# Other addresses in SBUF for the operands of the expert stage's products

## The chip, the core and the metric

The kernel runs on one core of a Trainium2 chip. The metric is the device time of one execution in microseconds.

## The reference, cut to what matters

```python
# x (50000, 256) f32, 25000 edges sorted by dst; 8 experts, w1 (8, 256, 1024), w2 (8, 1024, 256)
x = x + segment_sum_by_src_row(f16(layernorm(x))[dst] * f16(edge_weight))   # graph part
h = layernorm(x)
idx = argmax(softmax(h @ gate_w + gate_b))         # one expert per token, capacity 7813
hmid = relu(einsum("ecd,edf->ecf", buf, w1) + b1)  # buf: the tokens of each expert
y    = einsum("ecf,efd->ecd", hmid, w2) + b2
x = x + nan_to_num(y[token] * prob)
```

## The kernel before

Three stages run one after the other: the edges (gather, matmul sums, scatter-add), the routing of tokens to queues in HBM, and the experts. The expert stage takes units of 512 tokens (128x256 rows, four at a time). Each operand of a product is split into a high and a low fp32r part, so that every product is three matmuls. Per unit TensorE does 48 matmuls of 512 columns into `u_H` (first product), 8 transposes into `u_T`, and 96 matmuls of 256 columns into `u_Y` (second product), in program order. ScalarE makes `hm` and `hhi` from `u_H`, VectorE makes `hlo` and finishes `y`, GpSimd splits the next expert's weights and scatters the rows of the result. All buffers are placed one behind the other in SBUF, in the order in which the code asks for them.

Of the kernel before, what the change touches and what calls it, by code (L numbers as in the profile page):

```python
# [24 lines left out]
F32 = mybir.dt.float32  # L25
F32R = mybir.dt.float32r
# [4 lines left out]
P = 128  # L31
# [2 lines left out]
EPS = 1e-5  # L34
CAPACITY_FACTOR = 1.25
FLAG = float(1 << 20)


MEAN, RSTD, TOKEN, LOGIT = 256, 257, 258, 259
# [33 lines left out]
def edge_and_constants(nc, ctx, t):  # L73
# [75 lines left out]
    with nc.Block() as block:  # L149

        @block.sync
        def _(sp):
# [6 lines left out]
            def load(i, r):  # L159
# [10 lines left out]
                if isinstance(i, int) and i == 0 and r >= INPUTS - 1:  # L170

                    if r == INPUTS - 1:
# [7 lines left out]
            w1, w2, raw = t["w1"], t["w2"], t["raw"]  # L180
            WF = raw.shape[1] // 2
            sp.dma_start(raw[:, 0:WF].rearrange("p (k f) -> p k f", k=w1.shape[1] // P),
                         w1[0].rearrange("(k p) f -> p k f", p=P)).then_inc(weights_loaded, 16)
            sp.dma_start(raw[:, WF:2 * WF].rearrange("p (k d) -> p k d", k=w2.shape[1] // P),
                         w2[0].rearrange("(k p) d -> p k d", p=P)).then_inc(weights_loaded, 16)
# [197 lines left out]
def route_tokens(nc, ctx, t):  # L383
# [97 lines left out]
    with nc.Block() as block:  # L481
# [149 lines left out]
        def _(v):  # L631
# [96 lines left out]
            def slot(i, r, n):  # L728
# [16 lines left out]
                v.wait_ge(step_b, n.now())  # L745
                v.scalar_tensor_tensor(out=where[:], in0=kept[:], scalar=-FLAG, in1=where[:],
                                       op0=ALU.mult, op1=ALU.add).then_inc(step_b, n.inc())
                v.wait_ge(step_b, n.now())
                v.tensor_scalar(slot_i[:, r, :], where[:], FLAG, None, ALU.add).then_inc(slot_ready, 1)
                assert n.n == PER_B - CHOICE, n.n  # L750
# [61 lines left out]
def run_experts(nc, ctx, t):  # L812
# [11 lines left out]
    E, D, F = w1.shape  # L824
    N = out.shape[0]
    W = slots.shape[1]
    QUEUE, UNIT, UMAX = t["QUEUE"], t["UNIT"], t["UMAX"]
    KD, KF = D // P, F // P
    SUB = UNIT // P
    WF = KD * F  # L830
    assert KF * D == WF and E >= 6 and E % 2 == 0
    BLANK = UNIT + UNIT // 2
    HUGE = 1e4

    def sb(name, shape, dt):
        return ctx.enter_context(nc.sbuf_tensor(name, shape, dt))
# [2 lines left out]
        return ctx.enter_context(nc.semaphore(name))  # L839

    raw, whi, wlo = t["raw"], t["whi"], t["wlo"]
    b1r = sb("b1r", [E * KF, P], F32)
    b1c = sb("b1c", [P, E * KF], F32)
    b1e = sb("b1e", [P, KF], F32)
# [3 lines left out]
    blank = sb("blank", [P, BLANK // P, W], F32)  # L848
    scales = sb("scales", [P, SUB, 2], F32)
    token = sb("u_token", [P, SUB], I32)  # L850
    hn = sb("hn", [P, SUB, D], F32)
    xhi = sb("xhi", [P, KD, UNIT], F32R)
    xlo = sb("xlo", [P, KD, UNIT], F32R)
    hm = sb("hm", [P, KF, UNIT], F32)
    hhi = sb("hhi", [P, KF, UNIT], F32R)
    hlo = sb("hlo", [P, KF, UNIT], F32R)
    ex = sb("ex", [P, SUB, E], F32)
    total = sb("total", [P, SUB], F32)
    prob = sb("prob", [P, SUB], F32)
# [41 lines left out]
    w1_at = lambda w, b, k, f: w[:, b, k * F + f * P:k * F + (f + 1) * P]  # L901
    w2_at = lambda w, b, f: w[:, b, WF + f * D:WF + (f + 1) * D]

# [291 lines left out]
def build_program(nc, x, src, dst, edge_weight, gate_w, gate_b, w1, b1, w2, b2, out):  # L1195
    N, D = x.shape
    E = gate_w.shape[1]
    C = max(1, math.ceil(CAPACITY_FACTOR * N / E))
    UNIT = 4 * P
    UMAX = -(-C // UNIT)  # L1200
    QUEUE = (UMAX + 1) * UNIT
    W = LOGIT + E
    AGG = -(-(N + STEP) // (16 * P)) * (16 * P)
    t = dict(x=x, src=src, dst=dst, weight=edge_weight, gate_w=gate_w, gate_b=gate_b, w1=w1, b1=b1,
             w2=w2, b2=b2, out=out, C=C, QUEUE=QUEUE, UNIT=UNIT, UMAX=UMAX)
    t["agg"] = nc.dram_tensor("agg", (AGG, D), F16, kind="Internal").ap()
    t["slots"] = nc.dram_tensor("slots", (E * QUEUE, W), F32, kind="Internal").ap()
    with ExitStack() as outer:
        t["ident"] = outer.enter_context(nc.sbuf_tensor("ident", [P, P], F32))
        t["before"] = outer.enter_context(nc.sbuf_tensor("before", [P, P], F16))  # L1210
        t["ones"] = outer.enter_context(nc.sbuf_tensor("ones", [P, P], F16))
        t["eps"] = outer.enter_context(nc.sbuf_tensor("eps", [P, 1], F32))
        for name, n in (("first_unit", E + 1), ("first_row", E), ("first_blank", E),
                        ("half_unit", E), ("half_row", E)):
            t[name] = outer.enter_context(nc.sbuf_tensor(name, [1, n], I32))
        WF = w1.shape[1] * w1.shape[2] // P
        t["raw"] = outer.enter_context(nc.sbuf_tensor("raw", [P, 2 * WF], F32))
        with ExitStack() as ctx:
            edge_and_constants(nc, ctx, t)

        t["whi"] = outer.enter_context(nc.sbuf_tensor("whi", [P, 2, 2 * WF], F32R))
        t["wlo"] = outer.enter_context(nc.sbuf_tensor("wlo", [P, 2, 2 * WF], F32R))
        for phase in (route_tokens, run_experts):
            with ExitStack() as ctx:
                phase(nc, ctx, t)
# [22 lines left out]
```

## Time and profile before

| What | Value |
|---|---|
| Time, median of 3 runs | 3414.77 us (3408.41 to 3419.37) |
| Profiled execution's own time | 3414.81 us |
| Its span | 3413.0 us |
| PE busy | 2826.0 us (83%) |
| DVE busy | 2298.1 us (67%) |
| ACT busy | 1532.5 us (45%) |
| POOL busy | 1522.1 us (45%) |
| Chain that ended last: PE on `u_Y` | 28% of the span |
| Chain that ended last: PE on `u_H` | 27% of the span |
| 1900 to 2300 us: PE, DVE, ACT busy | 391.12, 290.33, 206.44 us of 400 |
| 1900 to 2300 us: matmuls, granted clock, DMA share | 2602, 0.99, 0.17 |

The span is the stretch from the first to the last instruction of the profiled execution. The granted clock is that of TensorE, as a share of its full speed. Busy times overlap between engines. The start of an instruction in the timeline less the start of the one before it on the same engine is the cadence; the modelled duration of a matmul is longer, as matmuls are pipelined.

### The profile page before, as it was taken

How to read it: one execution, taken by the hardware profiler on the slowest of the kernel's cores; microseconds unless marked ns; L12 is line 12 of the kernel's file. 1: busy time of each engine (PE TensorE's matmuls, PEld its weight loads, DVE VectorE, ACT ScalarE, POOL GpSimd, SP SyncE). 2: the span in 40 equal slices, each digit the busy share in tenths (PEclk: the TensorE clock that was granted, in tenths of full speed). 3: DMA queues.
4: the chain of work that ended last, by engine and by line, in shares of the span. 5: the costliest groups of instructions: out<-in, count | busy, mean ns of one | idle time of the engine just before them, and what ended most of it. 6: DMA issues, size and time to landing. Idle time of an engine off the chain costs nothing.

```text
span 3413.0 us, 59897 instructions
## 1 busy us (share of the span) xinstructions
PE 2826.0 (83%) x18806; PEld 2603.1 (76%) x18807; DVE 2298.1 (67%) x5841; ACT 1532.5 (45%) x2638; POOL 1522.1 (45%) x1183
## 2 busy tenths in 40 slices
PE   5633434278888994999999999899999999999998
PEld 4523423278888883998988999898999889998987
DVE  7644543377777774677777776777766776677676
ACT  3321211155555552554554554454544554554553
POOL 6788888657777773223222222323222232223122
PEclk9766666655555556999999999999999999999999
DMA  9544444399999973112111111211211111111111
GB/s 382 148 71 78 73 78 89 44 301 312 304 305 291 286 238 115 50 60 68 47 58 62 50 46 52 70 53 53 66 42 50 60 59 49 50 59 45 39 48 46
DMA packets 306537, 375.33 MB, mean 110 GB/s; under 512 B 34903, under 2 KB 266868, under 8 KB 303136
## 3 DMA queue, kind: packets, MB, share of 16 engines
q1 hardware_dynamic: 228736, 229.26, 21.8%
q0 software_dynamic: 77728, 145.22, 15.4%
q8 instruction: 31, 0.51, 0.1%
q14 instruction: 42, 0.34, 0.0%
HBM read 185.97 MB, written 196.46 MB: 112 GB/s over the span
## 4 chain that ended last, share of the span: by engine, by line
PE 57%; issue 2%; DVE 2%; DMA 0%; SPq 0%; DVEq 0%; ACT 0%; POOL 0%; ACTq 0%; POOLq 0%
PE u_Y L1187 28%; PE u_H L1173 27%; PE u_T L1155 2%; DVE y L1111 0%; DVE yo L1130 0%; DVE yo L1127 0%; DVE y L1116 0%; DMA slots<-blank 0%; DVE low L1121 0%; DVE yo L1125 0%; DMA u_pay<-slots 0%; DVE hlo L1098 0%; POOL out_x L1012 0%; DVE hn L1079 0%; DVEq L1097 0%
## 5 line engine op out<-in xcount | busy, mean ns | idle before, releaser
L1012 POOL DMA_INDIRECT out_x<-yo,u_token x348 | 436.9, 1255 | 1512.8 <-DVE yo L1132 1431.1
L1187 PE MATMUL u_Y<-whi,hhi 128*128 128x256 f32 x2784 | 785.0, 282 | 42.0 <-issue 26.2
L1187 PE MATMUL u_Y<-wlo,hhi 128*128 128x256 f32 x2784 | 776.3, 279 | 0.0
L1187 PE MATMUL u_Y<-whi,hlo 128*128 128x256 f32 x2784 | 775.7, 279 | 0.0
L1047 ACT ACTIVATE hm<-u_H,b1e 128x512 f32<-128x512 f32 (+1 forms) x736 | 489.7, 665 | 587.5 <-PE u_H L1173 576.7
L1173 PE MATMUL u_H<-xhi,whi 128*128 128x512 f32 (+1 forms) x1472 | 563.5, 383 | 12.6 <-issue 10.7
L1187 PEld LDWEIGHTS u_Y<-whi,hhi 128*128 128x128 f32 x2784 | 529.8, 190 | 44.8 <-issue 27.1
L1173 PE MATMUL u_H<-xhi,wlo 128*128 128x512 f32 (+1 forms) x1472 | 562.2, 382 | 0.0
L1173 PE MATMUL u_H<-xlo,whi 128*128 128x512 f32 (+1 forms) x1472 | 560.1, 380 | 0.0
L1187 PEld LDWEIGHTS u_Y<-wlo,hhi 128*128 128x128 f32 x2784 | 530.2, 190 | 0.0
L1187 PEld LDWEIGHTS u_Y<-whi,hlo 128*128 128x128 f32 x2784 | 529.8, 190 | 0.0
L540 POOL DMA_INDIRECT slots<-pay,slot_i x392 | 456.3, 1164 | 160.7 <-issue 123.3
L1098 DVE TENSOR_TENSOR hlo<-hm,hhi 128x512 fp32r<-128x512 f32 (+1 forms) x736 | 500.5, 749 | 19.2 <-ACT hhi L1051 16.2
L1111 DVE TENSOR_TENSOR y<-u_Y,b2e 128x256 f32<-128x256 f32 x348 | 123.7, 416 | 498.2 <-PE u_Y L1187 498.2
L1051 ACT ACTIVATE hhi<-hm 128x512 fp32r<-128x512 f32 (+1 forms) x736 | 448.5, 609 | 23.3
L226 POOL DMA_INDIRECT agg<-sums,target x200 | 327.7, 1638 | 66.7 <-issue 60.0
L605 PEld LDWEIGHTS ps_L<-gw,hT 128*128 128x128 f32 x1568 | 350.3, 332 | 0.1
L605 PE MATMUL ps_L<-gw,hT 128*128 128x8 f32 x1568 | 342.4, 352 | 0.0
L367 PE MATMUL ps_cnt<-ones,earlier 128*128 128x1 f16 x200 | 31.2, 168 | 362.8 <-DVE earlier L335 362.8
L1173 PEld LDWEIGHTS u_H<-xhi,whi 128*128 128x128 f32 x1472 | 277.2, 188 | 69.3 <-issue 12.2
L1173 PEld LDWEIGHTS u_H<-xlo,whi 128*128 128x128 f32 x1472 | 277.4, 188 | 53.9
L1173 PEld LDWEIGHTS u_H<-xhi,wlo 128*128 128x128 f32 x1472 | 277.6, 189 | 50.2
(137 smaller groups left out, 3890.9 us busy)
## 6 DMA issues: line engine op xcount, KB each, us to landing
u_pay<-slots SPq DMA_DIRECT2D x94, 534.0 KB
xt<-in_x SPq DMA_DIRECT2D x49, 1024.0 KB, 10.1
out_x<-pay SPq DMA_DIRECT2D x49, 1024.0 KB, 5.9
agg<-zeros SPq DMA_DIRECT2D x25, 1024.0 KB
at<-agg SPq DMA_DIRECT2D x49, 512.0 KB, 12.2
raw<-in_L_ffn_w POOLq DMA_DIRECT2D x14, 1024.0 KB, 6.5
src_row<-in_src SPq DMA_DIRECT2D x25, 512.0 KB, 4.7
slots<-blank SPq DMA_DIRECT2D x8, 801.0 KB, 5.1
```

Of the source, the lines that this page charges most:

```text
L226: pool.indirect_dma_start(out=agg[:, :], out_offset=bass.IndirectOffsetOnAxis(ap=target[:, r, c:c + 1], axis=0), in_=sums[:, r, c, :], in_ ...
L367: last = pe.matmul(ps_cnt[:, c:c + 1], earlier[:, h, c, :], ones[:, 0:1], start=(c == 0), stop=True)
L540: pool.indirect_dma_start(out=slots[:, :], out_offset=bass.IndirectOffsetOnAxis(ap=slot_i[:, r, g:g + 1], axis=0), in_=pay[:, r, g, :], in ...
L605: last = pe.matmul(logits[:, g, :], hT[:, g * KD + kd, :], gw[:, kd, :], start=(kd == 0), stop=(kd == KD - 1))
L1012: pool.indirect_dma_start(out=out[:, :], out_offset=bass.IndirectOffsetOnAxis(ap=token[:, s:s + 1], axis=0), in_=yo[:, s, :], in_offset=No ...
L1047: act.activation(hm[:, f, cols], ps_H[:, f % 2, cols], ACT.Relu, bias=b1e[:, f:f + 1])\
L1051: act.activation(hhi[:, f, cols], hm[:, f, cols], ACT.Copy).then_inc(hhi_ready, 1)
L1098: v.tensor_tensor(hlo[:, f, cols], hm[:, f, cols], hhi[:, f, cols].bitcast(F32), ALU.subtract)\
L1111: last = v.tensor_tensor(y[:, s, :], ps_Y[:, s, 0:D], b2e[:], ALU.add)
L1155: last = pe.transpose(ps_T[:, k, s * P:(s + 1) * P], hn[:, s, k * P:(k + 1) * P], ident[:])
L1173: last = pe.matmul(ps_H[:, f % 2, cols], w1_at(w, buf, k, f), a[:, k, cols], start=(j == 0), stop=(j == len(passes) - 1))
L1187: last = pe.matmul(ps_Y[:, s, 0:D], a[:, f, rows], w2_at(w, buf, f), start=(f == 0 and j == 0), stop=(f == KF - 1 and j == 2))
```

## The change

Two unused buffers are put in at the front of SBUF: one of 128 bytes per partition ahead of all else, one of 288 bytes ahead of `raw`. In the expert stage the buffers `hn`, `xhi`, `xlo`, `hm`, `hhi` and `hlo` are asked for first instead of behind the small ones. No instruction and no order of instructions is changed; all addresses behind the first buffer change, in every stage.

```diff
+LINE, PAD = 128, 288
@@ run_experts
     raw, whi, wlo = t["raw"], t["whi"], t["wlo"]
+    hn = sb("hn", [P, SUB, D], F32)
+    xhi = sb("xhi", [P, KD, UNIT], F32R)
+    xlo = sb("xlo", [P, KD, UNIT], F32R)
+    hm = sb("hm", [P, KF, UNIT], F32)
+    hhi = sb("hhi", [P, KF, UNIT], F32R)
+    hlo = sb("hlo", [P, KF, UNIT], F32R)
     b1r = sb("b1r", [E * KF, P], F32)
     b1c = sb("b1c", [P, E * KF], F32)
     b1e = sb("b1e", [P, KF], F32)
...
     token = sb("u_token", [P, SUB], I32)
-    hn = sb("hn", [P, SUB, D], F32)
-    xhi = sb("xhi", [P, KD, UNIT], F32R)
-    xlo = sb("xlo", [P, KD, UNIT], F32R)
-    hm = sb("hm", [P, KF, UNIT], F32)
-    hhi = sb("hhi", [P, KF, UNIT], F32R)
-    hlo = sb("hlo", [P, KF, UNIT], F32R)
     ex = sb("ex", [P, SUB, E], F32)
@@ build_program
     with ExitStack() as outer:
+        outer.enter_context(nc.sbuf_tensor("line_start", [P, LINE // 4], F32))
         t["ident"] = outer.enter_context(nc.sbuf_tensor("ident", [P, P], F32))
...
             t[name] = outer.enter_context(nc.sbuf_tensor(name, [1, n], I32))
+        outer.enter_context(nc.sbuf_tensor("line_end", [P, PAD // 4], F32))
         WF = w1.shape[1] * w1.shape[2] // P
         t["raw"] = outer.enter_context(nc.sbuf_tensor("raw", [P, 2 * WF], F32))
```

## Rows read from the trace of the kernel before

**Rows 1.** Costliest groups, whole span: line engine op, out<-in, count, busy, mean, idle before.

```profile
L1187 PE MATMUL u_Y<-whi,hhi 128*128 128x256 f32 x2784 | 785.0, 282 | 42.0 <-issue 26.2
...
L1173 PE MATMUL u_H<-xhi,whi 128*128 128x512 f32 (+1 forms) x1472 | 563.5, 383 | 12.6 <-issue 10.7
```

**Rows 2.** Timeline of TensorE, one unit: start us, duration us, instruction.

```profile
2387.44 0.41 PE L1187 MATMUL u_Y<-wlo,hhi 128*128 128x256 f32 x1
...
2392.13 0.41 PE L1187 MATMUL u_Y<-whi,hlo 128*128 128x256 f32 x1
...
2394.11 0.39 PE L1173 MATMUL u_H<-xhi,whi 128*128 128x512 f32 x1
...
2403.49 0.39 PE L1173 MATMUL u_H<-xhi,wlo 128*128 128x512 f32 x1
...
2404.72 0.28 PE L1187 MATMUL u_Y<-wlo,hhi 128*128 128x256 f32 x1
...
2410.85 0.28 PE L1187 MATMUL u_Y<-wlo,hhi 128*128 128x256 f32 x1
```

## The prediction

> TensorE bounds the expert stage, more than half of the span: it is busy for 391 of 400 us there, so its cadence sets the end, and only the cadence can change, since the change moves addresses alone. The groups hold about 3 x 2784 matmuls of 256 columns and 3 x 1472 of mostly 512 [rows 1].
>
> [...]
## The result, and the profile after

| | before | after |
|---|---|---|
| Time, median (8 runs each) | 3416.78 us | 3449.89 us |
| Ratio after to before | | 1.0099 (1.0088 to 1.0110) |
| Span of the profiled execution | 3413.0 us | 3449.3 us |
| `u_Y` matmuls, sum of the steps from start to start | 1006.0 us | 1048.8 us |
| `u_H` matmuls, the same sum | 970.5 us | 964.3 us |

The change makes the kernel 1.0% slower. The two sums are worked out from the timelines of TensorE, whose starts are printed to 0.01 us: each matmul is given the time until the next one starts. The second product takes 42.8 us more and the first 6.2 us less, together +36.6 us. The spans differ by 36.3 us. So the whole loss lies in these two products. The sums hold pauses too. The steps of `u_Y` under 160 ns, those at the full clock (granted clock 1.00) without a wait, come to 920.4 us before and 972.0 us after, +51.6 us. All its longer steps, at the slow clock or with a pause, come to 85.6 and 76.8 us. Among them are five pauses of 5.1 to 6.1 us before and four of 5.2 to 5.4 us after. So the cadence alone costs more than the kernel lost, and one pause fewer hides part of it. The experiments below have such pauses too, four or five of them in the two kernels that lose nothing and four or six in the two that lose as much as this one.

From the page of the kernel after: the chain by line, then the costliest groups that answer to [rows 1], with the weight load beside them.

```profile
PE u_Y L1188 29%; PE u_H L1174 26%; PE u_T L1156 2%; DVE y L1112 0%; DVE yo L1131 0%; DVE yo L1128 0%; DVE y L1117 0%; DMA slots<-blank 0%; DVE low L1122 0%; DVE yo L1126 0%; DMA u_pay<-slots 0%; DVE hlo L1099 0%; ACT hm L1048 0%; POOL out_x L1013 0%; DVE hn L1080 0%
...
L1188 PE MATMUL u_Y<-whi,hhi 128*128 128x256 f32 x2784 | 802.6, 288 | 35.8 <-issue 20.2
...
L1174 PE MATMUL u_H<-xhi,whi 128*128 128x512 f32 (+1 forms) x1472 | 564.5, 384 | 11.5 <-issue 8.8
L1188 PEld LDWEIGHTS u_Y<-whi,hhi 128*128 128x128 f32 x2784 | 540.5, 194 | 38.4 <-issue 20.9
```

The `u_Y` group is 17.6 us busier (785.0 in [rows 1]) with the same count, while the group of `u_H` hardly moves. The idle time ahead of it went down, so no new wait is at work.

Timeline of TensorE after the change, the lines that answer to [rows 2]: the slow clock just after a stall, then a unit's second product at full clock, then a first product.

```profile
2407.63 0.41 PE L1188 MATMUL u_Y<-wlo,hhi 128*128 128x256 f32 x1
...
2412.11 0.41 PE L1188 MATMUL u_Y<-wlo,hhi 128*128 128x256 f32 x1
...
2424.37 0.28 PE L1188 MATMUL u_Y<-wlo,hhi 128*128 128x256 f32 x1
...
2435.64 0.28 PE L1188 MATMUL u_Y<-whi,hlo 128*128 128x256 f32 x1
2435.76 0.40 PE L1174 MATMUL u_H<-xhi,whi 128*128 128x512 f32 x1
...
2446.44 0.39 PE L1174 MATMUL u_H<-xhi,wlo 128*128 128x512 f32 x1
```

At the slow clock (granted clock 0.50 in this stretch, as in the one of [rows 2]) 21 steps make 213.3 ns each; before they made 213.2. At full clock (granted clock 1.00) the second product's 94 steps make 119.9 ns, against 113.5 ns in [rows 2]. The first product's 47 steps make 227.2 ns, against 228.8. The modelled duration in the second column (0.28 us) doesn't show this: the starts must be subtracted.

The start of the expert stage has 512 columns at the slow clock (granted clock 0.50) in both kernels, the kernel before:

```profile
1333.01 0.63 PE L1173 MATMUL u_H<-xlo,whi 128*128 128x512 f32 x1
...
1338.13 0.54 PE L1173 MATMUL u_H<-xlo,whi 128*128 128x512 f32 x1
```

The same in the kernel after:

```profile
1332.99 0.63 PE L1174 MATMUL u_H<-xlo,whi 128*128 128x512 f32 x1
...
1336.83 0.57 PE L1174 MATMUL u_H<-xlo,whi 128*128 128x512 f32 x1
```

12 steps before and 9 after make 426.7 ns each. Half of the slow-clock step, 106.6 ns for 256 columns and 213.3 ns for 512, is an estimate of what the step would be at twice the granted clock if it went with the clock alone. What a full-clock step takes over it is called the excess here: for 256 columns 6.9 ns before, about a sixteenth, and 13.3 ns after, an eighth; for 512 columns 15.5 and 13.9 ns.

The other engines in that same second product: VectorE's last instruction in it and its next one (start, duration, instruction, idle time before and what ended it), ScalarE's last, and TensorE's timeline from there on.

```profile
2429.09 0.16 DVE L1107 RECIPROCAL prob<-total 128x4 f32<-128x4 f32 x1
2435.96 1.42 DVE L1112 TENSOR_TENSOR y<-u_Y,b2e 128x256 f32<-128x256 f32 x4 [6.71 <-PE u_Y L1188]
2429.46 0.23 ACT L1043 ACTIVATE ex<-u_pay 128x32 f32 x1 [3.63 <-issue]
2429.76 0.28 PE L1188 MATMUL u_Y<-wlo,hhi 128*128 128x256 f32 x1
```

The busy times of the stretch behind ScalarE's last instruction (us: PE, PEld, DVE, ACT, POOL; then clock, DMA share, GB/s):

```profile
2429.70:2435.64 5.94, 5.94 (x52) 5.94 (x51) 0.00 (x0) 0.00 (x0) 0.00 (x0) 1.00 0.00 0
```

For 5.9 us, more than half of the product, VectorE, ScalarE and GpSimd do nothing and the DMA share is 0.00. The 49 steps from 2429.76 to 2435.64 us make 120.0 ns there, as in the rest. So neither another engine's accesses nor a DMA's set this cadence.

The second product is not the only place with matmuls of 256 columns. Ten units of the stage are half units of 256 tokens, and in them the first product has 256 columns too, with the weights loaded and the activations streaming. The first such product, kernel before:

```profile
1540.16 0.28 PE L1173 MATMUL u_H<-xhi,whi 128*128 128x256 f32 x1
...
1541.40 0.28 PE L1173 MATMUL u_H<-xhi,wlo 128*128 128x256 f32 x1
```

The same in the kernel after:

```profile
1544.46 0.28 PE L1174 MATMUL u_H<-xhi,whi 128*128 128x256 f32 x1
...
1545.78 0.28 PE L1174 MATMUL u_H<-xhi,wlo 128*128 128x256 f32 x1
```

These first 11 steps, ahead of the product's first wait, make 113 ns before and 120 ns after, the values of the second product. So there 256 columns cost the same whichever of the two operands is the loaded one.

The stages ahead, by the busy times of stretches (us: PE, PEld, DVE, ACT, POOL; then clock, DMA share, GB/s), kernel before:

```profile
0.00:1400.00 1400.00, 875.51 (x5727) 820.13 (x5729) 850.35 (x3100) 523.42 (x1025) 1009.15 (x821) 0.62 0.67 191
1400.00:2000.00 600.00, 584.40 (x3891) 533.58 (x3890) 433.33 (x815) 308.26 (x489) 153.51 (x107) 0.99 0.17 55
```

The same stretches of the kernel after:

```profile
0.00:1400.00 1400.00, 874.80 (x5720) 818.88 (x5722) 849.64 (x3100) 523.19 (x1025) 1007.99 (x821) 0.61 0.67 191
1400.00:2000.00 600.00, 584.77 (x3835) 537.99 (x3834) 423.69 (x796) 299.11 (x475) 152.34 (x106) 0.99 0.16 54
```

Up to 1400 us the two kernels get equally far (5727 and 5720 matmuls), though all addresses moved, and the first matmul of the expert stage starts at 1332.5 us before and at 1332.4 us after. From 1400 to 2000 us TensorE is equally busy at the same clock, but does 3835 matmuls instead of 3891: the same engine at work all the time, with longer steps.

### The profile page after: what moved, and what is told of

Its sections match the earlier page's. It is cut to its first block, busy times and chain, and to the rows that moved or that the text cites. A ratio compares the mean times of both kernels' runs of the same rounds, so it can differ in the third digit from the quotient of the medians.

```text
span 3449.3 us, 59897 instructions
## 1 busy us (share of the span) xinstructions
PE 2868.9 (83%) x18806; PEld 2651.7 (77%) x18807; DVE 2296.2 (67%) x5841; ACT 1531.8 (44%) x2638; POOL 1520.9 (44%) x1183
## 4 chain that ended last, share of the span: by engine, by line
PE 57%; issue 2%; DVE 2%; DMA 0%; ACT 0%; SPq 0%; DVEq 0%; POOL 0%; ACTq 0%; POOLq 0%
PE u_Y L1188 29%; PE u_H L1174 26%; PE u_T L1156 2%; DVE y L1112 0%; DVE yo L1131 0%; DVE yo L1128 0%; DVE y L1117 0%; DMA slots<-blank 0%; DVE low L1122 0%; DVE yo L1126 0%; DMA u_pay<-slots 0%; DVE hlo L1099 0%; ACT hm L1048 0%; POOL out_x L1013 0%; DVE hn L1080 0%
## 5 line engine op out<-in xcount | busy, mean ns | idle before, releaser
L1188 PE MATMUL u_Y<-whi,hhi 128*128 128x256 f32 x2784 | 802.6, 288 | 35.8 <-issue 20.2
L1188 PE MATMUL u_Y<-wlo,hhi 128*128 128x256 f32 x2784 | 794.0, 285 | 0.0
L1188 PE MATMUL u_Y<-whi,hlo 128*128 128x256 f32 x2784 | 793.7, 285 | 0.0
L1188 PEld LDWEIGHTS u_Y<-whi,hhi 128*128 128x128 f32 x2784 | 540.5, 194 | 38.4 <-issue 20.9
L1188 PEld LDWEIGHTS u_Y<-wlo,hhi 128*128 128x128 f32 x2784 | 541.2, 194 | 0.0
L1188 PEld LDWEIGHTS u_Y<-whi,hlo 128*128 128x128 f32 x2784 | 540.6, 194 | 0.0
L1099 DVE TENSOR_TENSOR hlo<-hm,hhi 128x512 fp32r<-128x512 f32 (+1 forms) x736 | 490.9, 737 | 19.1 <-ACT hhi L1052 12.6
```

The lines of the kernel that those rows point to most:

```text
L1099: v.tensor_tensor(hlo[:, f, cols], hm[:, f, cols], hhi[:, f, cols].bitcast(F32), ALU.subtract)\
L1188: last = pe.matmul(ps_Y[:, s, 0:D], a[:, f, rows], w2_at(w, buf, f), start=(f == 0 and j == 0), stop=(f == KF - 1 and j == 2))
```

## The experiments

The built programs give the start of each buffer in a partition. What the experiments vary is the distance between the weights (`whi`, `wlo`) and the activations (`xhi`, `xlo`, `hhi`, `hlo`). In the first product the weights are what is loaded into the array and the activations stream. In the second it is the other way round. The remainders below are those modulo 256 bytes; slices inside a buffer start at multiples of 512 bytes, so the distance of any two slices has the same remainder.

| Kernel | weights at | activations at | distance | `hhi` starts at |
|---|---|---|---|---|
| before | 96 | 160 | 64 | 161952 |
| after | 0 | 0 | 0 | 128768 |
| empty buffers only | 0 | 64 | 64 | 162368 |
| new order only | 96 | 96 | 0 | 128352 |
| after, 64 bytes ahead of `hn` | 0 | 64 | 64 | 128832 |
| before, 192 bytes ahead of `hn` | 96 | 96 | 0 | 162144 |

Theory A: the distance counts. Theory B: each operand's own start counts. Theory C: the place in SBUF counts. The first four runs separate them.

### The empty buffers alone

```diff
+        outer.enter_context(nc.sbuf_tensor("line_start", [P, LINE // 4], F32))
...
+        outer.enter_context(nc.sbuf_tensor("line_end", [P, PAD // 4], F32))
```

> The two empty buffers alone, order of allocation as before: the weights (whi, wlo) start at 0 past a multiple of 256 bytes, the activations (hhi, hlo, xhi, xlo) at 64, all at multiples of 64; the distance between them modulo 256 is 64 and the activations sit high in SBUF (hhi at 162368), both as before the change. Theory A (what counts is the distance between the start of the operand that is loaded as weights and of the one that streams, modulo 256 bytes or more): the cadence of the second product stays at 113.5 ns and the time at 3417 us. Theory B (each operand's own start counts, and a multiple of 64 is the bad case): 120 ns as after the change, about 3450 us. Theory C (the place in SBUF counts, hhi near 162000 or near 128000): 113.5 ns and 3417 us.

Measured: 3413.62 us, ratio to before 0.9999 (0.9987 to 1.0011). Timeline of TensorE, one second product, 94 steps of 113.5 ns:

```profile
2447.00 0.28 PE L1188 MATMUL u_Y<-wlo,hhi 128*128 128x256 f32 x1
...
2457.67 0.28 PE L1188 MATMUL u_Y<-whi,hlo 128*128 128x256 f32 x1
```

All matmul operands now start at multiples of 64, which changes nothing. Theory B falls: an operand's own start at such a multiple neither costs nor saves.

### The new order alone

The diff of the change in the expert stage, without the two empty buffers.

> The new order alone, without the two empty buffers: weights and activations all start 96 bytes past a multiple of 256, so the distance modulo 256 is 0 and hhi is at 128352, both as after the change, but each start is 32 past a multiple of 64 as before. Theory A (distance): 120 ns in the second product, about 3450 us. Theory B (own start): 113.5 ns and 3417 us. Theory C (place in SBUF): 120 ns, 3450 us.

Measured: 3457.18 us, ratio 1.0123 (1.0102 to 1.0145). The same view, 94 steps of 119.9 ns:

```profile
2446.58 0.28 PE L1188 MATMUL u_Y<-wlo,hhi 128*128 128x256 f32 x1
...
2457.85 0.28 PE L1188 MATMUL u_Y<-whi,hlo 128*128 128x256 f32 x1
```

The loss is there in full with every start 32 bytes off a multiple of 64. Theories A and C stand. The kernel takes 7 us more than with the whole change. This is not the cadence: the steps of `u_Y` under 160 ns come to 969.1 us here (972.0 with the whole change). Its pauses and slow-clock steps take 93.6 us (76.8 there), with six pauses of over 5 us.

### The changed kernel with 64 bytes ahead of `hn`

```diff
+    gap = sb("gap", [P, 16], F32)
     hn = sb("hn", [P, SUB, D], F32)
```

> The changed kernel with 64 empty bytes ahead of hn: weights at 0, activations at 64 past a multiple of 256, all multiples of 64, distance 64 as before the change, hhi at 128832 as after it. Theory A (distance): 113.5 ns in the second product, 3417 us. Theory B (own start): 120 ns, 3450 us. Theory C (place): 120 ns, 3450 us.

Measured: 3415.36 us, ratio 1.0006 (0.9996 to 1.0016). One second product, 94 steps of 113.4 ns:

```profile
2445.62 0.28 PE L1189 MATMUL u_Y<-wlo,hhi 128*128 128x256 f32 x1
...
2456.28 0.28 PE L1189 MATMUL u_Y<-whi,hlo 128*128 128x256 f32 x1
```

64 bytes take back the whole loss, with the buffers still in the new order and the new place. Theory C falls.

### The kernel of before with 192 bytes ahead of `hn`

```diff
+    gap = sb("gap", [P, 48], F32)
     hn = sb("hn", [P, SUB, D], F32)
```

> The kernel of before with 192 empty bytes ahead of hn: weights and activations both 96 past a multiple of 256, distance 0 as after the change, hhi at 162144 as before it. Theory A (distance): 120 ns in the second product, about 3450 us. Theory B (own start): 113.5 ns, 3417 us. Theory C (place): 113.5 ns, 3417 us.

Measured: 3457.20 us, ratio 1.0126 (1.0105 to 1.0148). One second product, 94 steps of 119.9 ns:

```profile
2437.84 0.28 PE L1188 MATMUL u_Y<-wlo,hhi 128*128 128x256 f32 x1
...
2449.11 0.28 PE L1188 MATMUL u_Y<-whi,hlo 128*128 128x256 f32 x1
```

The loss can be made in the old order and the old place by the distance alone. Theory A held in all four. The three kernels at distance 0 have it modulo 512 as well. Those at distance 64 have 320 modulo 512 in the order of before and 64 in the changed kernel with the gap, with the same step; so these two distances, 256 bytes apart, behave alike.

### 64 bytes between `hm` and `hhi`

```diff
     hm = sb("hm", [P, KF, UNIT], F32)
+    gap = sb("gap", [P, 16], F32)
     hhi = sb("hhi", [P, KF, UNIT], F32R)
```

> The changed kernel with 64 empty bytes between hm and hhi: only hhi and hlo (loaded as weights in the second product) move to 64 past a multiple of 256, and what lies behind them; hn, xhi, xlo and hm stay at 0 beside the weights whi and wlo at 0. Theory A in its narrow form (the distance between the two operands of one and the same product counts, weight load against stream inside TensorE): the second product goes back to 113.5 ns and saves 8352 x 6.5 ns = 54 us, the first stays at 227.2 ns; the time is about 3396 to 3412 us. Rival D (the activations as a whole, with what ScalarE and VectorE read and write, or hn and xhi, must be off the weights): the second product stays near 120 ns and the time near 3450 us.

Measured: 3426.75 us, ratio 1.0041 (1.0029 to 1.0054). Timeline of TensorE over two units: second product, first product, second product.

```profile
2427.56 0.28 PE L1189 MATMUL u_Y<-wlo,hhi 128*128 128x256 f32 x1
...
2438.22 0.28 PE L1189 MATMUL u_Y<-whi,hlo 128*128 128x256 f32 x1
2438.34 0.40 PE L1175 MATMUL u_H<-xhi,whi 128*128 128x512 f32 x1
...
2449.02 0.39 PE L1175 MATMUL u_H<-xhi,wlo 128*128 128x512 f32 x1
...
2450.24 0.28 PE L1189 MATMUL u_Y<-wlo,hhi 128*128 128x256 f32 x1
...
2461.31 0.28 PE L1189 MATMUL u_Y<-whi,hlo 128*128 128x256 f32 x1
```

The first product stays at 227.2 ns, as its own operands stayed at distance 0, and the second leaves 119.9 ns, as only its operands moved. So each product follows the distance of its own two operands, and rival D (the activations as a whole must be off the weights) falls. But the time missed the expectation. The second product runs at 113.4 ns in one unit and at 117.8 ns in the next, nearly in turn: 39 of the 82 full units have the lower value and 43 the higher. Both values occur in the kernel of before too, where 80 of 82 units have the lower one, and with the gap ahead of `hn` 74 of 82. The sum of its steps is 1016.5 us, 32.3 us less than in the changed kernel, not 54. At distance 64 there are two steady patterns, then; what picks the one for a unit is open.

### The changed kernel with 128 bytes ahead of `hn`

```diff
+    gap = sb("gap", [P, 32], F32)
     hn = sb("hn", [P, SUB, D], F32)
```

> The changed kernel with 128 empty bytes ahead of hn: all activations 128 past a multiple of 256, weights at 0, distance 128. Theory A, if the sixteenth that is left at distance 64 is also a collision that shrinks with the distance: below 113.5 ns in the second product, down to 107 ns, and up to 54 us under the kernel of before, 3360 us. If only the distance 0 is special: 113.5 ns and 3415 us. Rival (the distance counts modulo 128 bytes): 120 ns and 3450 us.

The 107 ns are half of the slow-clock step of 213.3 ns. Measured: 3473.78 us in one run (so without an interval), 1.7% over the kernel of before. One first product and the second product behind it:

```profile
2442.15 0.39 PE L1175 MATMUL u_H<-xhi,whi 128*128 128x512 f32 x1
...
2453.08 0.39 PE L1175 MATMUL u_H<-xhi,wlo 128*128 128x512 f32 x1
...
2454.30 0.27 PE L1189 MATMUL u_Y<-wlo,hhi 128*128 128x256 f32 x1
...
2465.46 0.29 PE L1189 MATMUL u_Y<-whi,hlo 128*128 128x256 f32 x1
```

The second product takes 118.7 ns, between the values of distance 64 and 0, and the first 232.6 ns, above both. None of the three expectations held: the cost doesn't shrink with the distance, 0 is not the only bad value, and the cadences aren't those of distance 0 either.

## Why the prediction was wrong

The kernel took 3449.89 us where 3340 us, and a range of 3270 to 3418 us, had been forecast; the ratio to the kernel of before is 1.0099 (1.0088 to 1.0110).

**The main cause.** Each product has one operand that is loaded into the array and one that streams through it; one of the two is a weight buffer, the other an activation buffer. The change put the starts of these buffers at distance 0 modulo 256 bytes, where they had been 64 bytes apart. With that, 256-column matmuls of the second product start every 119.9 ns instead of every 113.5 ns at the full clock. There are 8352 of them on the path that sets the end: their steps, with the pauses between them, add up to 1048.8 us instead of 1006.0 us, +42.8 us. The first product, mostly of 512 columns, gains a little (227.2 against 228.8 ns, -6.2 us in sum). The net of 36.6 us is the difference of the two spans, 36.3 us; the medians differ by 33.1 us. The cadence of the second product alone costs 51.6 us (972.0 against 920.4 us of full-clock steps); 8.8 us of it are hidden by pauses and slow-clock stretches that add up to less, which nothing ties to the distance. With 64 empty bytes between weights and activations the changed kernel took 3415.36 us, its loss gone. With 192 empty bytes, which bring the distance to 0, the kernel of before took 3457.20 us.

**TensorE bounds the expert stage and only its cadence can change: right.** It was as busy after the change as before (584.77 and 584.40 of 600 us), at the same clock, and got 1.4% fewer matmuls done (3835 for 3891).

**The stages ahead cost nothing: right.** The first matmul of the expert stage started at 1332.5 us before and at 1332.4 us after.

**"the excess may instead belong to fp32r at this clock, whatever the address": not so for its size.** At the slow clock (granted clock 0.50) a 256-column step is 213.2 ns at distance 64 and 213.3 ns at distance 0, and a 512-column step 426.7 ns at both, so the distance costs nothing there. At the full clock (1.00) the addresses alone took the excess of 256 columns from 6.9 to 13.3 ns. In no run was it absent: the lowest steady steps were 113.4 and 227.2 ns, against 106.6 and 213.3.

**"Aligned, one line of 6.7 ns goes from each matmul": this step failed.** The 85 us of gain are summed from it (56 and 29 us; the second comes to 29.6). No run shows the 6.7 ns, or a fetch in lines. The number is near the excess of 6.9 ns that 256 columns have before, and nothing else spoke for it. The 3412 us that the prediction gave for no effect have no source, as the kernel of before had taken 3414.77. With the two empty buffers alone, in the old order of allocation, all operands of the products start at multiples of 64 bytes, and the kernel took 3413.62 us, ratio 0.9999 (0.9987 to 1.0011), with the step still at 113.5 ns. With the new order of allocation alone they all start 32 bytes off, and the step is 119.9 ns. An operand's own start doesn't matter here; its distance from the other operand does. The trace of before held a warning: the excess of 512 columns was 15.5 ns (228.8 against 213.3), more than twice the 6.7 ns. The prediction put what remained, its 21 cycles, down to contention without a row for it, and no run shows that either. The excess of the 512 columns moved with the distance as well: 13.9 ns at 0, 15.5 at 64 and 19.3 at 128.

**Slower by over 0.3%, with a chance of 0.10: this came true.** "No other engine steps in" holds: the steps stay at 120.0 ns through 5.9 us in which VectorE, ScalarE and GpSimd are idle and the DMA share is 0.00, and moving only `hhi` and `hlo` by 64 bytes changed only the second product (from 119.9 ns to 113.4 and 117.8), while the first stayed at 227.2 ns. So it is a matter between the operand that is loaded and the one that streams in TensorE, where 64 bytes between the two are worth 5.6% of the step (119.9 against 113.5 ns). One reading is a fixed cost for each weight load. At distance 0 it fits: the excess is about the same for 256 and 512 columns (13.3 and 13.9 ns, from 119.9 and 227.2 ns), and there is one weight load of 128 columns to each (2784 loads to 2784 matmuls in the group of `u_Y`). At distance 64 (6.9 and 15.5 ns) and 128 (12.1 and 19.3) it is not the same for both, which this reading leaves unexplained. What takes this time inside TensorE was not shown.

**What stays open.** Why distance 64 has two patterns of 113.4 and 117.8 ns, and what picks one: with only `hhi` and `hlo` moved by 64 bytes the units take them nearly in turn, and the kernel took 3426.75 us. Also what the cost is as a function of the distance: the kernel was slower at 0 than at 64, and slower than either at 128 in one run (118.7 and 232.6 ns, 3473.78 us). The two other kernels at distance 0, with the new order alone and with the 192 bytes, took 3457.18 and 3457.20 us, 7 us more than the changed kernel at the same step of 119.9 ns. Pauses and slow-clock steps of the second product take 93.6 and 85.2 us in them, against 76.8 us in the changed kernel; why is not known. Other distances, and whether the excess can be brought to nothing, were not tried.

## What to carry to other kernels

This was seen with fp32r products in one kernel. Where TensorE is busy all the time at the full clock, subtract starts in its timeline and compare with half of the step that the same matmul has in a stretch at granted clock 0.50 (119.9 against 106.6 ns here). If there is an excess, look at the distance modulo 256 bytes between the operand that is loaded and the one that streams, not at either one's alignment. A small buffer put in, or a new order of allocation, can move such a kernel by 1% or more (1.0% to 1.7% here) with no instruction changed, so a comparison of two versions should hold these distances fixed. An excess that fits a round fraction is not yet a cause: it should have to explain a second shape as well.

## What the runs showed of the hardware that was not expected

- fp32r pairs of a 128-column weight load and a matmul, at the full clock (granted clock 1.00): 113.4 to 113.5 ns per 256 columns with the operands 64 bytes apart (modulo 256), 117.8 ns in some units; 119.9 ns at distance 0; 118.7 ns at 128. Per 512 columns: 228.8, 227.2 and 232.6 ns. All are above half of the step at granted clock 0.50, which is 106.6 ns for 256 columns and 213.3 ns for 512 (steps of 213.3 and 426.7 ns).
- The effect has opposite signs for two widths: going from 64 to 0 costs 6.4 ns per matmul of 256 columns and saves 1.6 ns per matmul of 512. It goes with the width and not with the role of the buffers: where the first product has 256 columns, with the weights loaded and the activations streaming, its first 11 steps make 113 ns at 64 and 120 ns at 0, like those of the second product, where the activations are loaded.
- The longer cadence needs no other engine's and no DMA's traffic: 120.0 ns holds for 49 steps in which VectorE, ScalarE and GpSimd are idle and the DMA share is 0.00.
- A cadence can be steady within a unit and differ from one unit to the next with the same addresses of the operands and the same code (113.4 and 117.8 ns).
